# Layer 0 of a two-layer graph kernel: ScalarE scales the cell one-hots by key and weight, TensorE sums them by slot

**Profiler page.** How to read it: one execution, slowest core, us unless ns; L and a number is a source line. 1 busy time by engine, 2 the same in 40 slices (tenths; PEclk the granted TensorE clock), 3 DMA queues, 4 the chain that set the end, 5 groups by cost and what they waited for, 6 DMA issues and landing times.

```text
span 5644.1 us, 189405 instructions
## 1 busy us (share of the span) xinstructions
PE 4525.4 (80%) x66078; PEld 3721.5 (66%) x66078; DVE 4035.5 (71%) x7123; ACT 2262.4 (40%) x9311; POOL 3882.2 (69%) x3727
## 2 busy tenths in 40 slices
PE   1377777777777777777777775899999999999999
PEld 1366666666666666666667665677777777777775
DVE  8898898888988888888888885444444444444443
ACT  4244444444444444444444443233333333333332
POOL 4377676666666767666676674777777777777774
PEclk7698889888898988989888896999999999999999
DMA  1433333333333332222222222544444444444443
GB/s 66 130 100 101 100 100 106 97 103 100 100 104 97 103 95 72 77 72 73 76 71 77 73 75 79 129 111 111 110 113 113 108 113 111 111 110 113 113 108 81
DMA packets 536416, 550.70 MB, mean 98 GB/s; under 512 B 127024, under 2 KB 497872, under 8 KB 535351
## 3 DMA queue, kind: packets, MB, share of 16 engines
q1 hardware_dynamic: 374917, 430.11, 26.5%
q0 software_dynamic: 116800, 94.44, 8.1%
q10 hardware_dynamic: 44640, 25.42, 1.7%
HBM read 457.36 MB, written 92.22 MB: 97 GB/s over the span
## 4 chain that ended last, share of the span: by engine, by line
PE 56%; DVE 28%; issue 10%; DVEq 3%; POOL 1%; DMA 1%; ACT 1%; SPq 0%; ACTq 0%; POOLq 0%
DVE xres L894 11%; PE ps L1595 9%; PE ps L1508 9%; PE ps L1606 7%; PE ps L1529 6%; DVE rows L1191 5%; PE ps L1588 5%; PE ps L1540 4%; PE ps L1592 4%; DVE rel_b L894 4%; PE ps L1490 3%; DVE xres L1135 3%; PE ps L1481 2%; PE ps L1574 2%; PE ps L1483 2%
## 5 line engine op out<-in xcount | busy, mean ns | idle before, releaser
L614 POOL DMA_INDIRECT g<-table,stage x2100 | 2119.4, 1009 | 1044.8 <-issue 564.7
L651 POOL DMA_INDIRECT slot_attributes<-g,stage_slot x1550 | 1659.3, 1071 | 521.2 <-issue 489.3
L784 ACT ACTIVATE ea<-ps,rows 128x64 f32<-128x64 f32 x5096 | 1109.5, 329 | 1439.7 <-PE ps L1529 1435.6
L1529 PE MATMUL ps<-rows 128*64 128x64 f32 x20384 | 850.0, 236 | 562.9 <-DVE rows L1191 562.9
L1529 PEld LDWEIGHTS ps<-rows 128*64 128x64 f32 x20384 | 748.9, 147 | 635.0 <-DVE rows L1191 576.7
L1508 PE MATMUL ps<-xres 128*98 128x128 f32 x5200 | 765.0, 303 | 192.0 <-issue 130.0
L1508 PEld LDWEIGHTS ps<-xres 128*98 128x98 f32 x5200 | 671.6, 185 | 272.8 <-issue 243.2
L1540 PE MATMUL ps<-rel_b,ea 128*64 128x112 f32 x10192 | 776.4, 281 | 57.4 <-ACT ea L784 56.1
L856 ACT ACTIVATE relw<-ps 128x448 f32<-128x448 f32 x434 | 236.8, 546 | 1193.5 <-PE ps L1595 1193.5
L894 DVE TENSOR_TENSOR rel_b<-ps,rows 128x784 f32<-128x784 f32 x728 | 702.8, 965 | 13.8 <-PE ps L1540 13.7
L1540 PEld LDWEIGHTS ps<-rel_b,ea 128*64 128x64 f32 x10192 | 633.2, 149 | 92.5 <-ACT ea L784 68.3
(11 more groups left out here) (189 smaller groups left out, 6013.4 us busy)
## 6 DMA issues: line engine op xcount, KB each, us to landing
rows<-cell_rows SPq DMA_DIRECT2D x1162, 224.0 KB
slot_attributes<-g SPq DMA_DIRECT2D x62, 784.0 KB
relw<-slot_attributes SPq DMA_DIRECT2D x434, 112.0 KB
g<-table,stage POOLq DMA_INDIRECT x2100
ea<-in_edge_attr_dram SPq DMA_DIRECT2D x315, 80.0 KB
g<-in_edge_attr_dram ACTq DMA_DIRECT2D x310, 80.0 KB
slot_attributes<-g,stage_slot POOLq DMA_INDIRECT x1550
table<-rows SPq DMA_DIRECT2D x20, 312.5 KB
```

Of the source, the lines that this page charges most:

```text
L614: nc.gpsimd.indirect_dma_start(out=g[:, s, j, :], out_offset=None, in_=table_dram[L][:, :], in_offset=bass.IndirectOffsetOnAxis(ap=stage[: ...
L651: nc.gpsimd.indirect_dma_start(out=ea_dram[:, :], out_offset=bass.IndirectOffsetOnAxis(ap=stage_slot[:, c:c + 1], axis=0), in_=ea_out[:, u ...
L784: last = nc.scalar.mul(found[:, g % 2, n, :], found_p(g)[:, n, :], slot_w[:, m:m + 1])
L1529: last = nc.tensor.matmul(found_p(g)[h * POS:(h + 1) * POS, n, :], lo_oh[:, g % 3, n, h, :], tab[:, h * HALF + g * GT + n, :], start=True, ...
```

**Old kernel.**

- median of three runs: 5649.0 us (5644.6 to 5654.1)
- the profiled execution, own time: 5646.3 us
- its span (first to last instruction): 5644.1 us
- mean granted TensorE clock: 0.917 of full
- busy PE, DVE, ACT, POOL over the span: 80%, 71%, 40%, 69%
- end of a round's sorting to the next one's (L791, 103 distances): 30.57 us

**Reference program.**

```python
def _L0_gnn_ref(features, src, dst, edge_w, weight, b):
    degs = segment_sum(ones_like(edge_w), dst)
    norm = where(degs > 0, rsqrt(degs), 0.0)[:, None]
    h = features * norm
    msg = h[src] * edge_w[:, None]
    agg = segment_sum(msg, dst)
    return (agg * norm) @ weight.T + b

x = x + L0(relu(layernorm(x)), src, dst, edge_weight, ...)
x = x + L1(relu(layernorm(x)), src, dst, edge_attr_32, ...)
```

**Modification.** Key and weight are multiplied into the *cell* one-hot now, on ACT, and the *place* one-hot stands unscaled in PE:

- `values_of(r)` copies the round's key and weight into one float tile (two ACT copies of 128x25). `scale_cells(r, s)` takes the place of `widen_cells`: for each of the five columns and for key and weight, one `scalar.mul` of 128x98 with a per-partition scale, so 50 in a round. The results lie in a ring of four sections.
- `sort_values` takes `pos_oh` (bf16, 64 columns) as the standing operand and the scaled cells (float, 2 x 49 moving columns) as the other, once for each half of the cells, the two halves into the upper and lower 64 partitions of `slots_p`. The sum has slots on partitions at once. PE's order has two sections at beat 5 and three at beat 6.
- `place_values` is gone from DVE. `sorted_out` evacuates 128x98. `turn_sorted` transposes the keys alone (for the row numbers), at beat 0; `slot_columns` is one copy, 128x49. `cell_rows` works on 49x128 and reads PSUM, and comes after the beat's `find(1, 2)` on DVE; `store_rows` is one DMA in place of two.
- On DVE, `add_round`'s register load of its base address is moved ahead of `mark_rows` and `slot_nodes`; `rank_in_cells` is split in two; `mark_window`, `weigh_window`, `mark_places` and the addresses move by up to one beat.
- ACT's order: `slot_weights` ahead of `sorted_out` at beat 0; `values_of` at beat 1; one `scale_cells` after `weigh_rows` at each of the beats 1 to 5.

```diff
-    RING = 3
+    RING = 4
...
+        cells_more = sb("cells_more", [P, TILES * 2 * CELLS])
...
+        cells_kw = []
+        for u in range(RING - 1):
+            m, at = part(xmem, at, TILES * 2 * CELLS)
+            cells_kw.append(m.rearrange("p (j v c) -> p j v c", j=TILES, v=2))
...
-        cells_p = ps[0:CELLS, 6, 0:2 * POS]
-        turned = ps[:, 4, 0:2 * P].rearrange("p (v c) -> p v c", v=2)
+        slots_p = ps[:, 6, 0:2 * HALF].rearrange("p (v m) -> p v m", v=2)
+        turned = ps[0:HALF, 0, 0:P]
...
             def store_rows(r):
                 sp.wait_ge(b_lo, r + 1)
-                to = lo_dram[one(r), :].rearrange("o (m h q) -> o m h q", h=2, q=POS)
-                for h in range(2):
-                    sp.dma_start(to[:, :, h, :].rearrange("o m q -> (o m) q"), lo_b[h * HALF:(h + 1) * HALF, :]).then_inc(b_lo_stored, 16)
+                sp.dma_start(lo_dram[one(r), :].rearrange("o (m x) -> (o m) x", x=P), lo_b[0:HALF, :]).then_inc(b_lo_stored, 16)
...
             def slot_columns(r):
-                act.wait_ge(b_turned, r + 1)
+                act.wait_ge(b_evac, r + 1)
                 wait(act, b_d, r)
-                wait(act, b_weight, r)
-                for h in range(2):
-                    hs, cs = slice(h * POS, (h + 1) * POS), slice(h * HALF, (h + 1) * HALF)
-                    nc.scalar.copy(slot_i[hs, :], turned[hs, 0, cs])
-                    last = nc.scalar.copy(slot_v[hs, :], turned[hs, 1, cs])
-                last.then_inc(b_slot, 1)
+                nc.scalar.copy(slot_i, slot_kv[:, 0, :]).then_inc(b_slot, 1)
...
-            def widen_cells(r, s):
+            def values_of(r):
                 act.wait_ge(b_cell, r + 1)
+                wait(act, b_cast, SECTIONS * r)
+                nc.scalar.copy(kv_row[:, 0, :], key[:, one(r), :].rearrange("p r k -> p (r k)")).then_inc(b_kv, 1)
+                nc.scalar.copy(kv_row[:, 1, :], wgt[:, one(r), :].rearrange("p r k -> p (r k)")).then_inc(b_kv, 1)
+
+            def scale_cells(r, s):
+                if s == 0:
+                    act.wait_ge(b_kv, 2 * r + 2)
                 if s >= RING:
                     act.wait_ge(b_sum, SECTIONS * r + s - RING + 1)
                 else:
-                    wait(act, b_sum, SECTIONS * r + s - RING + 1)
-                nc.scalar.copy(cell_f[:, s % RING, :, :], cell_oh[:, s * TILES:(s + 1) * TILES, :]).then_inc(b_cast, 1)
+                    wait(act, b_sum, SECTIONS * r + s - RING + 1 if s > 0 else SECTIONS * r)
+                for j in range(TILES):
+                    k = s * TILES + j
+                    for v in range(2):
+                        last = nc.scalar.mul(cells_kw[s % RING][:, j, v, :], cell_oh[:, k, :], kv_row[:, v, k:k + 1])
+                last.then_inc(b_cast, 1)
...
                     if beat == 0:
+                        if finds:
+                            slot_weights(i - 2)
                         if turns:
                             sorted_out(i - 1)
-                        if finds:
-                            slot_weights(i - 2)
...
-                    if beat == 6 and sorts:
-                        widen_cells(i, 4)
+                    if beat == 1 and sorts:
+                        values_of(i)
                     if finds:
                         weigh_rows(i - 2, beat)
-                    if sorts:
-                        for s in {2: (0, 1), 3: (2,), 5: (3,)}.get(beat, ()):
-                            widen_cells(i, s)
+                    if sorts and 1 <= beat <= SECTIONS:
+                        scale_cells(i, beat - 1)
...
             def sort_values(r, s):
+                if s == 0:
+                    pe.wait_ge(b_pos, r + 1)
+                    wait(pe, b_evac, r)
                 pe.wait_ge(b_cast, SECTIONS * r + s + 1)
-                pe.wait_ge(b_vals, SECTIONS * r + s + 1)
-                if s == 0:
-                    wait(pe, b_evac, r)
                 for j in range(TILES):
-                    last = nc.tensor.matmul(cells_p, cell_f[:, s % RING, j, :],
-                                            vals[:, s % RING, j, :, :].rearrange("p v q -> p (v q)"),
-                                            start=(s == 0 and j == 0), stop=(s == SECTIONS - 1 and j == TILES - 1))
+                    for h in range(2):
+                        last = nc.tensor.matmul(slots_p[h * POS:(h + 1) * POS, :, :], pos_oh[:, s * TILES + j, :],
+                                                cells_kw[s % RING][:, j, :, h * HALF:(h + 1) * HALF],
+                                                start=(s == 0 and j == 0), stop=(s == SECTIONS - 1 and j == TILES - 1))
                 last.then_inc(b_sum, 1)
...
             def turn_sorted(r):
                 pe.wait_ge(b_evac, r + 1)
-                pe.wait_ge(b_own, r + 1)
-                wait(pe, b_slot, r)
-                for v in range(2):
-                    last = nc.tensor.transpose(turned[:, v, 0:CELLS], sorted_v[0:CELLS, v, :, :].rearrange("p h q -> p (h q)"),
-                                               ident[0:CELLS, 0:CELLS])
-                last.then_inc(b_turned, 1)
+                wait(pe, b_lo, r)
+                pe.sem_inc(turn, 1)
+                nc.tensor.transpose(turned, slot_kv[:, 0, :], ident[:, :]).then_inc(b_turned, 1)
```

DVE's step and its new order:

```diff
+                    adds = within(i, 3, NB + 2)
                     if sorts:
                         mark_cells(i)
+                    if adds:
+                        base = start_of(i - 3)
                     if finds:
                         mark_rows(i - 2, 1)
+                        slot_nodes(i - 2, late)
+                    if adds:
+                        add_round(i - 3, i, base)
+                    if finds:
+                        mark_nodes(i - 2, 0)
+
+                    find(1, 2)
                     if turns:
                         cell_rows(i - 1)
...
                     find(2, 3)
                     if sorts:
                         choose_starts(i)
+                        fold_starts(i)
+
+                    find(3, 4)
                     if gathers:
                         mark_window(0, NB * TPR + i * TILES).then_inc(oh_made, 1)
                     if sorts:
                         rank_in_cells(i)
 
-                    find(3, 4)
+                    find(4, 5)
+                    if sorts:
+                        mark_places(i)
                     if gathers:
                         weigh_window(i)
-                    if sorts:
-                        mark_places(i)
-                        place_values(i, 0)
...
-                    find(4, 5)
-                    if sorts:
-                        place_values(i, 1)
-                        place_values(i, 2)
+                    find(5, 6)
                     if not late and within(i, 0, SL - 1):
                         slot_addresses(i)
-
-                    find(5, 6)
                     if gathers:
                         add_section(i, i - 2)
-                    if sorts:
-                        place_values(i, 3)
 
                     find(6, 7)
-                    if sorts:
-                        place_values(i, 4)
```

More of the change, by code:

```diff
@@ L186, in gnn_preln_two_layers @@
         rank = m.rearrange("p (r k) -> p r k", k=TPR)
-        sorted_v = quad[:, :, :].rearrange("p o d -> p (o d)").rearrange("p (v h q) -> p v h q", v=2, h=2)
-        lo_i, at = part(rows2, at, POS, i32)
-        lo_b, at = part(rows2, at, POS // 2, bf16)
+        m, at = part(rows2, at, 2 * HALF)
+        slot_kv = m.rearrange("p (v m) -> p v m", v=2)
+        lo_i, at = part(rows2, at, P, i32)
         slot_i, at = part(rows2, at, HALF, i32)
-        slot_v, at = part(rows2, at, HALF)
         slot_w, at = part(rows2, at, HALF)
@@ L195, in gnn_preln_two_layers @@
         assert at <= NC * D
+        m = quad[:, :, :].rearrange("p o d -> p (o d)")
+        base_b, at = part(m, 0, CELLS // 2, bf16)
+        red, at = part(m, at, TPR)
+        red_in, at = part(m, at, TPR)
+        lo_b, at = part(m, at, P // 2, bf16)
+        kv_row, at = part(m, at, 2 * TPR)
+        kv_row = kv_row.rearrange("p (v k) -> p v k", v=2)
         t_lo, at = part(rows2, 0, SL * TPR)
@@ L206, in gnn_preln_two_layers @@
         offsets = flat(oh[:, :, :, :], "s j w")[:, 0:NB * SECTIONS]
+        folded = flat(oh[:, 1:, :, :], "s j w")[:, 0:TPR * HALF // 2 + 1].bitcast(bf16)[:, 0:TPR * HALF].rearrange("p (k c) -> p k c", c=HALF)
         slot_oh = wide_b[:, 0:4 * GT * DW].bitcast(fp32).rearrange("p (u m d) -> p u m d", u=2, m=GT)
@@ L212, in gnn_preln_two_layers @@
         zeros, at = part(m, at, GT * ED)
+        spare, at = part(m, at, TPR)
+        spare_start, at = part(m, at, SL)
         idx_f, rel_f, wgt_f = flat(idx[:, :, :], "r k"), flat(rel, "r k"), flat(wgt, "r k")
@@ L761, in slot_weights @@
                 wait(act, b_msg, NGRP * r)
-                nc.scalar.copy(slot_w, slot_v).then_inc(b_weight, 1)
```

(30 more changed lines are left out.)

59 lines of the change are left out of this document (17 added, 42 removed).

**Forecast.** Near-bounds were DVE (27.2 us) and POOL (26.9) in a 30.57 us step. POOL's 26.9 plus 0.7 gives 27.6, 2.97 less; times 103 is 306 us off 5646.3, plus 2.7 for the median: 5343 us, range 5250 to 5520.

**Outcome.** New time over old: 0.9666, so faster.

The changed kernel takes 5460.9 us (median of four runs, 5456.0 to 5463.2), the kernel before 5646.9 beside it: a ratio of 0.9666 (95% interval 0.9653 to 0.9678), 186 us less. That lies inside the range and 118 us above the forecast of 5343. DVE fell, ACT rose from 40% to 61% of the span.

What follows compares the result with a forecast made beforehand.

Steps and rivals of the forecast that it cites:

- DVE's part: DVE in layer 0: place_values (4.0 us) and 0.76 us of load idle go, leaving 23.3 us of work a step.
- the gap above the busiest engine: Step time above DVE's 27.2 us: 3.3 us idle, of which 2.3 waiting for PE and 0.76 register-load issue.
- ACT's part: ACT: fifty scalings at 0.233 us add 11.7 us; 23.6 us of work a step, a round of 24.9 us.
- PE's part: PE's sorting: 100 instructions at 0.053 us, 5.3 us a step, 0.6 less than before.
- POOL as the next limit: POOL's calls and DMA issue, untouched by the change, bind at 26.9 us a step.
- 0.7 us of loss: Allowance of 0.7 us a step above POOL's 26.9, giving a step of 27.6 us.
- the chain across engines: From ACT's last scaling through DVE and PE: sorts done by 22.1, mark_rows ends 24.6, all within POOL's 26.9 us.
- the second: Rival: ACT binds, scalings cost 0.27 to 0.32 us, step 28.9 us at 0.30, about 5475 us; chance 0.25.
- the fifth: Rival: no change, DVE's gain reappears as waiting for PE's later find_rows, 5649 us; chance 0.04.
- the forecast case: POOL binds: 26.9 to 28.3 us a step, 5274 to 5415 us; chance 0.55.
- The signs named in advance: Profile if right: evacuations 27 to 28 us apart, POOL's index wait under 1 us a step, scalings 0.23 us apart.

Runs made afterwards that it cites:

- run 4: The kernel before, with only add_round's register load moved ahead of mark_rows on DVE: 5646.3 us, ratio 0.9995.
- run 8: The changed kernel with DVE scaling one section of five instead of ACT, weigh_window left where the change puts it: 5456.1 us, ratio 0.966.
- Run 5: The changed kernel with weigh_window put back ahead of find(4, 5) and mark_places on DVE: 5312.9 us, ratio 0.9407.
- run 11: The changed kernel with weigh_window put back ahead of mark_places and 9 scatters a step in place of 15: 5145.5 us, ratio 0.9112.
- both cuts: The changed kernel with ACT's scalings as plain copies and 9 scatters a step in place of 15: 5367.6 us, ratio 0.9501.
- run 6: The changed kernel with weigh_window put back ahead of mark_places, scalings as plain copies and 9 scatters in place of 15: 5005.0 us, ratio 0.886.
- ring of five: The changed kernel with five section buffers instead of four, so ACT's last scaling needn't wait for PE: 5383.4 us, ratio 0.9531.

**Why the prediction was right, and where a step of it missed.**

**DVE's part** came as worked out: 4.0 us of `place_values` less and the load hidden, 23.3 us of work forecast, 22.9 found. But in run 4 the load alone was worth nothing: its idle time went into a wait for PE that came after it. The prediction gave it a part in closing the gap above the busiest engine, and that part was wrong.

**ACT's part** was mis-sized. A scaling was taken at 0.233 us; ten take 2.85 us with the last at some 0.43, so (2.85 - 0.43) / 9 = 0.269 us each, 1.8 us more for fifty; ACT was busy for 24.6 us a step where 23.6 of work were forecast. The estimate worked out from the Trainium skill, "ScalarE: Activation LUTs", section "What ACT_TABLE_LOAD costs", 0.268 us, agrees with this trace, while for the 64 columns out of PSUM the row of before had 0.203 where the same rule gives 0.239. The three DMA issues were not costed: they hold the next ACT instruction for 1.3 us a step. As an amount of work this did not decide the time: run 8 takes 2.6 us off ACT and gains nothing. Both do lie on the branch through the last scaling, though, and what they cost there no run prices.

**PE's part** came near 5.3 us, but not by the price that was taken. At full clock two sections of 20 instructions start 0.85 us apart (2026.07 and 2026.92), 4.3 us for 100. In the step above the first two sections ran mostly at the lower clock and took 2.6 us, the other three 2.6 as well, 5.2 in all.

**POOL as the next limit**, at 26.9 us, and 0.7 us of loss above it, was the forecast. Run 5 is that case: 27.0 us of calls and issue in a step of 27.33, and 5313 us against the forecast of 5343; run 11 shows that it is POOL that binds there. The changed kernel as it stands doesn't get there. (By the prediction's own sum, 26.9 us a step is 5271 us and not 5274.)

**The step that failed** is the chain across engines, in the words "DVE reaches `mark_places` at 20.0, so PE sorts two sections by 22.1". It followed the sorts and left out what stands ahead of them in PE's order: `window_sums` of beat 4. The diff moved `weigh_window` from ahead of `find(4, 5)` and `mark_places` to behind both, and the prediction priced the moved operations by their length alone. It costs 148 us, more than the 118 us by which the forecast was missed. It was also not among the rivals: the second (ACT binds, about 5475 us) came near in time, and run 8 shows that it is not what happens; the fifth had the right wait growing, from another cause and with another price. That 5461 us lies inside the range is in part luck: the forecast case ends at 5415, and the range reached 5520 for the sake of the second. The signs named in advance came out mixed too: POOL's gathers waited 0.8 us a step for ACT's indices, under the 1 us that was said, but evacuations are 28.8 us apart and not 27 to 28, and scalings 0.27 and not 0.23.

In the kernel before, `window_sums` did not wait: there PE sorts the first section at beat 4, ahead of `window_sums`, and for that needs `place_values`, which come after both `weigh_window` and `mark_places`. PE did stand idle there, 57.6 us or 1.8 a step, at the sort. The change took that sort out of beat 4, and with it this wait, but moved `weigh_window` back as well, and `window_sums` now waits 3.1 us a step.

The best version that computes everything is run 5: 0.9407 of the kernel before, 2.7% under the changed kernel (5312.9 over 5460.9).

**What to carry to other kernels.**

When a change reorders an engine that runs a hand-written order, list for each moved operation who waits for it on another engine and what is queued behind that waiter; a 0.3 us operation moved behind 3.2 us of others cost 148 us here. An engine's busy share tells nothing about this: ACT at 24.6 of 28.76 us looked like the bound and was not, which one run that only took a middle section off ACT showed. Cut two suspects together as well as one by one: that both cuts gained no more than the better of them alone is what exposed the third limit.

**What was not expected of the hardware.**

PE's lower clock lengthens a chain that already waits. Three stretches of the changed kernel's step above (columns as in the earlier trace rows, the clock after PE, PEld, DVE, ACT, POOL): through the first two sorted sections (2021.00), through the last three (2025.20), and shortly after the 3.08 us wait (2019.00).

```profile
2021.00:2023.40 2.40, 2.40 (x41) 2.40 (x40) 0.00 (x0) 0.99 (x5) 1.94 (x2) 0.66 0.37 114
...
2025.20:2027.50 2.30, 2.30 (x58) 2.30 (x56) 2.30 (x3) 2.09 (x11) 1.89 (x2) 1.00 0.27 84
...
2019.00:2021.00 2.00, 2.00 (x39) 2.00 (x35) 0.69 (x2) 2.00 (x10) 1.52 (x2) 0.56 0.36 117
```

The granted clock is 0.56 and 0.66 after the wait, so PE runs for most of these 4.4 us at 1.2 GHz, and 1.00 (2.4 GHz) later. Whether this wait is what lowered it isn't shown: the clock was 1.00 right behind the wait, until 2019.00, and 0.50 already ahead of it, from 2013.50 to 2015.20. The 38 instructions of the two sections take 2.58 us there, where 38 at the later pace of 0.85 us for 20 would take 1.6. Over 500 us the mean is 0.86 in the changed kernel, and 0.98 in run 6:

```profile
1500.00:2000.00 500.00, 392.14 (x8813) 365.24 (x8814) 465.56 (x708) 412.29 (x2183) 308.70 (x285) 0.98 0.38 103
```

Why ACT's scaling out of SBUF costs 0.04 us more than the weighing out of PSUM predicts stays open: source, destination and size differ together, and no run separates them. Of the 0.96 us between 27.80 and 28.76, the ring of five removed 0.74; the rest was not pursued.
